# Eight PSUM banks in one pool, products by single token tiles, and a new order of work on every engine, in a four-layer block on one core

## The chip, the cores and the metric

The kernel runs on one core of a Trainium2 chip. The metric is the device time of one execution in microseconds, less is better. The core has five engines that run side by side, each through its own list of instructions in order: TensorE (PE), VectorE (DVE), ScalarE (ACT), GpSimd (POOL) and SyncE (SP, which issues most of the DMAs here). They wait for each other on semaphores only.

## What is computed

Eight batches (B = 8) of 512 tokens with 256 channels, in float32, go through four residual layers, each of which normalizes its input and its output:

```python
x = x + layernorm(attention(layernorm(x)))     # latent attention, 16 heads, causal softmax
x = x + layernorm(ffn0(layernorm(x)))          # 1024 hidden, relu squared, weights made ternary
x = x + layernorm(mixer(layernorm(x)))         # cos and sin waves, running sums over tokens
x = x + layernorm(ffn1(layernorm(x)))          # 1024 hidden, relu
...
scores = (q @ k.T + q_rope @ k_rope.T) / scale # attention, for each head
attn = softmax(causal(scores)) @ v
...
re_k, im_k = cos(k_val * theta), sin(k_val * theta)          # mixer
num_re, num_im = cumsum(p_w * re_k), cumsum(p_w * im_k)      # over the tokens
y = silu(sums over M of (num_re, num_im) / cumsum(p_w) times the query parts)
```

The batches are independent of each other.

## The kernel before

The work is cut into **items**: an item is a step of one batch, such as one attention score tile or one hidden group of a dense layer. Four chains of items say what is done in which sequence.

- Chain **a** is the attention, batch after batch. After the projections (`q`, `k`, `v` and others) come 40 units. Unit n has an item `S` (two to eight matmuls of scores into one PSUM bank, L948), then on DVE the mask and row maximum or sum (L1439), on ACT the exponential (L1203), an item `T` on PE (four transposes, L956), a copy of these out of PSUM by ACT (L1210) or DVE, and after certain units an item `PV` (the product with v, L974). After each ten units ACT copies the PV sum out (L1215) and PE transposes it (`OT`, L983); then `attnT` and the output product `out` (L883).
- Chain **d** is the dense work: the first feed-forward layer (`fxT`, `fc`, `fproj`), the mixer's input products (`zxT`, `z`, `query`, `total`), the mixer's output product (`oout`), the second feed-forward layer (`gxT` transposes L865, `gc` L873, `gproj` L883), with the norms between them (sums of squares L1146, scaling L1137, residual sums L1359).
- Chain **m** is the mixer: `turn` (L1261 on ACT in the first and last batch), `frac` (L1507), `fold`, `cos`, `sin` (L1266, L1270, L1273), `scan` (L1516, a running sum along 512 tokens), `mix` (L1525), and on PE `gather` (L1042), which adds up what eight mixes left; then `gate` and `silu`.
- Chain **p** prepares weights once, while attention 0 runs (L1095 and L1101 on PE, L1301 on ACT).

Dense work and mixers of earlier batches are spread between the attention units of later ones. Where they stand is written out by hand, for each engine, in the table `MERGE`: a string such as `a34 p a24` takes 34 items of chain a, one of p, 24 of a. Each engine runs its items in exactly that order and stops at the first one whose data or bank is not there.

Every product goes into one of the eight PSUM banks, and PE may fill a bank only when the last result in it has been copied out ("drained"). `plan_banks` gives each result a bank: chain a goes round the banks 0, 1, 2 (with five banks for the S, T and OT of batch 0), chain d round 4, 5, 6; PV always adds up in bank 3 (the signal `o_copied` frees it), `gather` always in bank 7.

```python
last[chain] = (last[chain] + 1) % 3 if chain == "a" else 4 + (last[chain] - 3) % 3
```

So an S tile waits for the bank that was filled three fills of chain a earlier.

Of the kernel before, what the change touches and what calls it, by code (L numbers as in the profile page):

```python
# [13 lines left out]
P = 128  # L14
# [53 lines left out]
def attention_items(b):  # L68
# [17 lines left out]
    items += ["attnT"] + ["norm+"] * after + ["out", ("ystats", 0), ("ystats", 1)] + ["xT+"] * after + [("sum", 0), ("sum", 1)]  # L86
    return steps(b, items)


def first_dense_items(b):  # L90

    return steps(b, [("fc", g) for g in range(HC)] + [("fproj", 0), ("fystats", 0), ("fsum", 0), ("zstats", 0), ("znorm", 0), ("fproj", 1),
                     ("fystats", 1), ("zxT", 0), ("fsum", 1), ("zstats", 1), ("znorm", 1), ("zxT", 1), ("z", 2), "weights", ("z", 0), "ratio", ("z", 1), ("query", 0), ("query", 1), "total", "rates",
                     ("query", 2), ("query", 3)])


def second_dense_items(b):

    return (steps(b, ["oout", ("oystats", 0), ("oystats", 1), ("osum", 0), ("osum", 1), ("gstats", 0), ("gstats", 1), ("gnorm", 0),
                       ("gxT", 0), ("gnorm", 1), ("gxT", 1)] + [("gc", g) for g in range(HC)]) + head_items(b + 2) +  # L100
            steps(b, [("gproj", 0), ("gystats", 0), ("gsum", 0), ("gproj", 1), ("gystats", 1), ("gsum", 1)]))
# [43 lines left out]
def chains():  # L145

    dense = head_items(0) + first_dense_items(0) + steps(0, [("late", n) for n in range(3)]) + head_items(1)
    for b in range(1, B):
# [31 lines left out]
    "act":  # L180
# [43 lines left out]
def merged(engine):  # L224
# [7 lines left out]
    for c, items in left.items():  # L232
        assert next(items, None) is None, (engine, c)
    return order


def turn_on_act(b):
    return b in (0, B - 1)

# [1458 lines left out]
```

## Time and profile before

| | before |
|---|---|
| median of 3 runs | 1407.12 us (1404.32 to 1527.14) |
| span of the profiled execution | 1405.9 us; its whole time is not listed apart from the span |
| PE busy | 1216.6 us, 87% |
| DVE busy | 1089.1 us, 77% |
| ACT busy | 1052.2 us, 75% |
| POOL busy | 333.9 us, 24% |
| mean granted TensorE clock | 0.936 |

The span is the time from the first to the last instruction of one execution. Busy is what an engine worked; the ends of pipelined matmuls are modelled, so that neighbouring matmuls overlap in the rows and a short wait behind one can be hidden. The rows speak of tiles by the program's names: `ps` is PSUM, `work` the shared scratch buffer, `xnd` a normalized input of chain d. A note such as `[1.09 <-ACT work L1210]` at a row's end says that the engine stood idle for 1.09 us before it, until ACT's instruction of line 1210 had ended.

### The profile page before, as it was taken

To read this page: it belongs to the slowest core of one execution; us is meant where nothing else is said; L and a number is where in the kernel's file an instruction comes from. 1 tells how busy PE (TensorE), PEld (TensorE's weight loads), DVE (VectorE), ACT (ScalarE), POOL (GpSimd) and SP (SyncE) were. 2 spreads that over 40 slices of the span, in tenths; PEclk is the share of its full clock that TensorE was granted. 3 is DMA by queue.
4 is the path that set the end of the run, shared out by engine and by line. 5 is a ranking of instruction groups with operands and counts; after the bars stand their busy time and mean duration, and the time that the engine had idled before them with its cause. 6 is when DMAs were issued, how large, how long until landed. Compare 5 with 4: busy or idle time off the path is not lost.

```text
span 1405.9 us, 23146 instructions
## 1 busy us (share of the span) xinstructions
PE 1216.6 (87%) x8060; PEld 778.2 (55%) x8060; DVE 1089.1 (77%) x2259; ACT 1052.2 (75%) x2103; POOL 333.9 (24%) x317
## 2 busy tenths in 40 slices
PE   5889885999899988998799989999899988977347
PEld 2575653465556754675556755666566655534224
DVE  3683388788788979889788989898688988887830
ACT  4675788797959878797859888788949887458522
POOL 3944110520133102320124112310133110510101
PEclk9799996999999999999999999999999999998669
DMA  8504141514142123521333041523151140031100
GB/s 254 113 9 102 27 130 42 115 31 116 46 102 72 23 75 88 126 46 41 98 91 82 24 128 28 132 44 103 38 120 38 26 131 28 23 96 50 37 0 15
DMA packets 72084, 101.65 MB, mean 72 GB/s; under 512 B 10640, under 2 KB 44064, under 8 KB 71968
## 3 DMA queue, kind: packets, MB, share of 16 engines
q1 hardware_dynamic: 71968, 100.16, 27.3%
q8 instruction: 66, 1.08, 0.3%
q14 instruction: 50, 0.41, 0.1%
HBM read 74.44 MB, written 25.69 MB: 71 GB/s over the span
## 4 chain that ended last, share of the span: by engine, by line
PE 54%; DVE 16%; ACT 16%; issue 6%; POOL 5%; SPq 1%; DMA 1%; POOLq 0%; DVEq 0%; ACTq 0%
PE ps L873 19%; PE ps L883 15%; PE ps L956 5%; DVE work L1516 4%; ACT work L1203 4%; PE ps L1042 4%; DVE work L1439 3%; PE ps L974 3%; PE ps L948 3%; ACT work L1210 3%; DVE work L1507 2%; ACT xnd L1146 2%; DVE work L1525 2%; PE ps L865 1%; DVE work L1394 1%
## 5 line engine op out<-in xcount | busy, mean ns | idle before, releaser
L1516 DVE TENSOR_TENSOR_SCAN work<-work 128x512 f32<-128x512 f32 x256 | 313.1, 1255 | 39.5 <-ACT work L1270 37.8
L1203 ACT ACTIVATE work<-work 128x384 f32<-128x384 f32 (+3 forms) x512 | 264.4, 559 | 54.6 <-DVE work L1439 52.7
L1439 DVE CUSTOM_DVE_ANT_0 work<-ps,work 128x384 f32<-128x384 f32 (+3 forms) x512 | 228.0, 486 | 90.8 <-PE ps L948 87.0
L752 POOL TENSOR_TENSOR later_norms<-later_norms,singles 128x2 f32<-128x2 f32 x112 | 97.0, 867 | 768.9 <-ACT xnd L1146 465.4
L956 PE MATMUL ps<-ident,work 128*128 128x128 f32 x1280 | 203.4, 285 | 21.4 <-DVE work L1439 10.2
L956 PEld LDWEIGHTS ps<-ident,work 128*128 128x128 f32 x1280 | 151.8, 145 | 84.5 <-issue 35.3
L1210 ACT COPY work<-ps 128x512 f32<-128x512 f32 x300 | 169.9, 573 | 7.8 <-PE ps L956 7.3
L1525 DVE TENSOR_TENSOR work<-work 128x1024 f32<-128x1024 f32 x128 | 160.0, 1250 | 4.3
L948 PE MATMUL ps<-work 96*128 96x384 bf16 (+3 forms) x512 | 124.1, 310 | 38.7 <-ACT work L1210 32.1
L873 PE MATMUL ps<-led_xTd,wf 128*128 128x512 f32 x256 | 120.3, 621 | 3.9 <-issue 3.9
L873 PE MATMUL ps<-led_xTd,wfc 128*128 128x512 f32 x256 | 118.0, 596 | 0.0
L883 PE MATMUL ps<-wpr,hid 128*128 128x256 f32 x512 | 115.4, 385 | 2.5 <-POOL hid L772 2.5
L883 PE MATMUL ps<-wf,hid 128*128 128x256 f32 x512 | 114.8, 385 | 0.8 <-issue 0.8
L883 PEld LDWEIGHTS ps<-wf,hid 128*128 128x128 f32 x512 | 98.7, 194 | 15.9 <-issue 2.5
L883 PEld LDWEIGHTS ps<-wpr,hid 128*128 128x128 f32 x512 | 97.4, 193 | 17.2 <-POOL hid L772 3.6
L1507 DVE SCALAR_TENSOR_TENSOR work<-work,smalls 128x512 f32<-128x512 f32 x128 | 95.2, 785 | 6.4 <-ACT work L1261 4.8
L772 POOL TENSOR_TENSOR hid<-hid 128x512 f32<-128x512 f32 x64 | 79.8, 1259 | 84.6 <-ACT hid L1225 84.5
L1266 ACT ACTIVATE work<-work 128x1024 f32<-128x1024 f32 x64 | 67.1, 1055 | 40.3 <-DVE work L1507 40.1
L974 PE MATMUL ps<-work 128*32 128x128 f32 x2560 | 94.8, 288 | 0.0
L1042 PE MATMUL ps<-work,sel 128*32 128x512 f32 x512 | 67.2, 646 | 31.7 <-DVE work L1525 31.6
L948 PEld LDWEIGHTS ps<-work 96*128 96x128 bf16 x512 | 42.7, 99 | 93.2 <-ACT work L1210 43.1
L873 PEld LDWEIGHTS ps<-led_xTd,wf 128*128 128x128 f32 x256 | 49.4, 199 | 62.2 <-issue 62.1
(176 smaller groups left out, 1950.7 us busy)
## 6 DMA issues: line engine op xcount, KB each, us to landing
work<-values SPq DMA_DIRECT2D x64, 256.0 KB, 3.1
work<-ratios SPq DMA_DIRECT2D x64, 256.0 KB, 3.2
scratch<-work SPq DMA_DIRECT2D x32, 384.0 KB, 4.7
work<-scratch SPq DMA_DIRECT2D x64, 192.0 KB, 3.9
work<-scratch SPq DMA_DIRECT2D x64, 128.0 KB, 4.2
x_in<-x SPq DMA_DIRECT2D x8, 512.0 KB, 6.7
work<-scratch SPq DMA_DIRECT2D x64, 64.0 KB, 4.3
values<-work SPq DMA_DIRECT2D x16, 256.0 KB, 3.2
```

What stands on the lines that cost most here:

```text
L873: i = mm(dst, l, r, start=j == 0, stop=j == len(pairs) - 1)
L883: i = mm(ps[:, bank(b, name), t * D:(t + 1) * D], lhs[:, j, tt * P:(tt + 1) * P], rhs[:, j, :], start=j == 0, stop=j == n_k - 1)
L948: i = mm(out_of(b, name)[:, at:at + nk], stack[0:SROWS, hg % 2, 0, j, qt * P:(qt + 1) * P], stack[0:SROWS, hg % 2, 1, j, 0:nk], start=True ...
L956: i = tr(ps[:, bank(b, name), t * P:(t + 1) * P], sc[:, n % 4, t * P:(t + 1) * P], ident[:])
L974: i = mm(ps[32 * j:32 * j + 32, PV, qt * P:(qt + 1) * P], v_all[:, v0:v0 + 32], pt[:, (hg * UNITS + u) % 6, at + t * P:at + (t + 1) * P], ...
L1042: i = mm(ps[l * W:(l + 1) * W, bank(b, f"mem{quad}"), :], sel[:], ring[:, at, m, :], start=half == 0 and m == 0, stop=half == 1 and m == M ...
L1203: i = s_.activation(part_of, part_of, ACT.Exp, scale=-1.0, bias=nmax[:, row:row + 1])
L1210: s_.copy(pt[:, n % 6, 0:nk], out_of(b, name)[:, 0:nk]).then_inc(*drains(b, name))
L1439: i = v_.tensor_tensor_reduce(sc[:, n % 4, at:at + nk], out_of(b, name)[:, at:at + nk], base_of(qt), -SCORE_SCALE, BIG, ALU.add, ALU.min, ...
L1507: i = v_.scalar_tensor_tensor(ring[:, SIN_HALF[r], m, :], kvr[:, slot, :], turns[:, r, m:m + 1], whole[:, COS_HALF[r], m, :], ALU.mult, AL ...
L1516: v_.tensor_tensor_scan(ring[:, at, m, :], pwr[:, slot, :], ring[:, at, m, :], 0.0, ALU.mult, ALU.add).then_inc(*scanned.one)
L1525: v_.tensor_tensor(both, both, qc[:, half * MH:(half + 1) * MH], ALU.mult).then_inc(*mixed.one)
```

## The change

No arithmetic changes: the same matmuls, copies, scans and DMAs are issued. Three things move.

1. All eight banks form one pool. A table of digits, one for each bank fill, gives the banks in PE's order of filling; PV sums and gather sums take banks from the pool like everything else. `filled` and `drained` are counted apart, since PV and gather signal their end by signals of their own; `o_copied` is gone.
2. `out`, `fproj`, `oout` and `gproj` each become four items of one token tile (`token_out`) in place of one or two items; two tiles still share a bank, which the first of them waits for and the second marks as filled.
3. The table `MERGE` is a new one for all five engines.

```diff
-    items += ["attnT"] + ["norm+"] * after + ["out", ("ystats", 0), ("ystats", 1)] + ["xT+"] * after + [("sum", 0), ("sum", 1)]
+    items += ["attnT"] + ["norm+"] * after + token_items("out", 0) + [("ystats", 0)] + token_items("out", 1) + [("ystats", 1)]
...
+def token_items(item, half):
+    return [(item, 2 * half), (item, 2 * half + 1)]
...
 MERGE = {
     "pe":
-        "a5 p a3 p a6 p4 a34 p a24 p a31 p3 a6 p a p a p a p a p a5 d a2 d a2 d a4 d6 a3 d a6 d a3 d a6 d a12 "
+        "a2 p a4 p a3 p2 a p a p a27 p a3 p a4 p a26 p a p a11 p2 a13 p a p a7 p a19 d a2 d2 a4 d6 a3 d a9 d a2 "
...
+BANKS = """
+0123450123450132450132450132401534025430243502435124035241324512435214302154321042310234120345201342
...
 def plan_banks():
-    last = {"a": 2, "d": 6, "first": 2}
...
+    place, uses, fills, banks = {}, [0] * 8, [0] * 8, iter("".join(BANKS.split()))
+    for chain, b, item, n in order_of("pe"):
+        for name in names_of(item, n) if chain != "p" else ():
+            k = int(next(banks))
+            uses[k] += 1
+            fills[k] += item not in ("PV", "gather")
+            place[b, name] = (k, uses[k], fills[k])
...
-            def tokens_out(b, tag, half, lhs, rhs, n_k):
-                name = f"{tag}{half}"
-                may_fill(pe, b, name)
-                for t in range(2):
-                    tt = 2 * half + t
...
+            def token_out(b, tag, tt, lhs, rhs, n_k):
+                name = f"{tag}{tt // 2}"
+                if tt % 2 == 0:
+                    may_fill(pe, b, name)
...
+                if tt % 2:
+                    i.then_inc(*fills(b, name))
...
                     if k == 0:
-                        need(pe, o_copied, b, hg)
+                        may_fill(pe, b, f"PV{hg}")
...
-                    need(pe, o_copied, b, n + 1)
+                    is_drained(pe, b, f"PV{n}")
...
-                    s_.copy(osb, ps[:, PV, :]).then_inc(*o_copied.one)
+                    s_.copy(osb, out_of(b, f"PV{n // len(SUMS)}")).then_inc(*drains(b, f"PV{n // len(SUMS)}"))
```

Between two uses of a bank, counted in fills of any bank, the median goes from 4 to 7 for S, from 4 to 7 for T, from 4 to 6 for OT and from 3 to 8 for `gc`; it goes from 27 to 7 for PV and from 66 to 8 for `gather`. The lines of the new kernel stand 10 to 12 further down (S L960, T L968, OT L995, gather L1053, the L1146 sums L1156).

PE's list around the second OT of batch 3, before: S are the rows of L948, T those of L956, OT L983, and `exped` says that the exponential of the unit is there.

```order
L948 MATMUL ps<-work 128x384 [waits bank2_drained]
L948 MATMUL ps<-work 128x128
L956 MATMUL ps<-ident,work 128x128 [waits exped,bank0_drained]
L956 MATMUL ps<-ident,work 128x128 x3
L983 MATMUL ps<-ident,work 128x128 [waits o_copied,bank1_drained]
L983 MATMUL ps<-ident,work 128x128 x3
L948 MATMUL ps<-work 128x384 [waits bank2_drained]
L948 MATMUL ps<-work 128x128
L956 MATMUL ps<-ident,work 128x128 [waits exped,bank0_drained]
L956 MATMUL ps<-ident,work 128x128 x3
L948 MATMUL ps<-work 128x256 [waits bank1_drained]
L948 MATMUL ps<-work 128x256
```

The same place of PE's list in the new kernel (S L960, T L968, gather L1053, OT L995):

```order
L960 MATMUL ps<-work 128x384 [waits bank2_drained]
L960 MATMUL ps<-work 128x128
L968 MATMUL ps<-ident,work 128x128 [waits exped,bank3_drained]
L968 MATMUL ps<-ident,work 128x128 x3
L1053 MATMUL ps<-work,sel 32x512 [waits mixed,bank0_drained]
L1053 MATMUL ps<-work,sel 32x512 x7
L995 MATMUL ps<-ident,work 128x128 [waits bank4_drained,bank6_drained]
L995 MATMUL ps<-ident,work 128x128 x3
L960 MATMUL ps<-work 128x384 [waits bank5_drained]
L960 MATMUL ps<-work 128x128
L968 MATMUL ps<-ident,work 128x128 [waits exped,bank2_drained]
L968 MATMUL ps<-ident,work 128x128 x3
```

The sequence of S, T and OT is nearly the same, but each now waits for one of seven banks in place of three, and the gather for bank 0 in place of its own bank 7.

ACT's list at the end of attention 4, from the mixer output's sums of squares (`xnd<-ps`, batch 2) to the copies of `gxT` (L1130), before:

```order
L1146 ACTIVATE xnd,later_norms<-ps,singles 128x256 x2
L1266 ACTIVATE work<-work 128x1024
L1146 ACTIVATE xnd,later_norms<-ps,singles 128x256 x2
L1125 COPY xTa<-ps 128x512 x2
L1146 ACTIVATE xnd,later_norms<-x,singles 128x256 x4
L1137 ACTIVATE xnd<-x,later_norms 128x256 x2
L1266 ACTIVATE work<-work 128x1024
L1137 ACTIVATE xna<-x_in,first_norms 128x256 x4
L1146 ACTIVATE x,later_norms<-ps,singles 128x256 x4
L1130 COPY led_xTd<-ps 128x2x256
L1137 ACTIVATE xnd<-x,later_norms 128x256 x2
```

The same place of ACT's list in the new kernel (L1156 sums of squares, L1147 scaling, L1140 `gxT` copy, L1213 exponentials, L1220 and L1225 copies of the attention):

```order
L1156 ACTIVATE xnd,later_norms<-ps,singles 128x256 x2
L1156 ACTIVATE xnd,later_norms<-x,singles 128x256 x2
L1213 ACTIVATE work<-work 128x256 x2
L1220 COPY work<-ps 128x512 x4
L1156 ACTIVATE xnd,later_norms<-x,singles 128x256 x2
L1147 ACTIVATE xnd<-x,later_norms 128x256 x2
L1225 COPY work<-ps 128x512
L1276 ACTIVATE work<-work 128x1024
L1140 COPY led_xTd<-ps 128x2x256
L1147 ACTIVATE xnd<-x,later_norms 128x256 x2
```

The sums of squares of `oout` now stand among the attention's last exponentials, and the second scaling (the last `xnd<-x` row) follows the first `gxT` copy; before, it stood behind the next batch's norm (`xna<-x_in`) and the sums of squares of `out` (`x,later_norms<-ps`).

ACT's list at the start of the last batch's mixer, before: L1261 are the turns, L1146 and L1137 the norm of batch 6's second feed-forward layer, L1266 folds, L1270 cosines.

```order
L1261 ACTIVATE work<-work,smalls 128x512 x2
L1146 ACTIVATE xnd,later_norms<-ps,singles 128x256 x4
L1261 ACTIVATE work<-work,smalls 128x512 x2
L1146 ACTIVATE xnd,later_norms<-x,singles 128x256 x4
L1137 ACTIVATE xnd<-x,later_norms 128x256 x2
L1266 ACTIVATE work<-work 128x1024 x2
L1130 COPY led_xTd<-ps 128x2x256
L1137 ACTIVATE xnd<-x,later_norms 128x256 x2
L1270 ACT_TABLE_LOAD
L1270 ACTIVATE work<-work,singles 128x1024
L1130 COPY led_xTd<-ps 128x2x256
```

The same place of ACT's list in the new kernel (L1271 turns, L1276 folds, L1280 cosines, L1283 sines, L1260 a query copy):

```order
L1271 ACTIVATE work<-work,smalls 128x512 x8
L1276 ACTIVATE work<-work 128x1024 x2
L1280 ACT_TABLE_LOAD
L1280 ACTIVATE work<-work,singles 128x1024 x2
L1260 COPY work<-ps 128x512
L1156 ACTIVATE xnd,later_norms<-ps,singles 128x256 x4
L1283 ACTIVATE work<-work 128x1024 x2
L1276 ACTIVATE work<-work 128x1024 x2
L1280 ACTIVATE work<-work,singles 128x1024 x2
L1283 ACTIVATE work<-work 128x1024 x2
L1156 ACTIVATE xnd,later_norms<-x,singles 128x256 x2
```

All turns, two folds and two cosines now stand ahead of the sums of squares of batch 6, which stood between the turns before.

Some places are not printed here. On DVE at the start of the first mixer (batch 1's attention), unit 39's L1439 stood behind eight scans and three mixes and now stands ahead of the first scan; on ACT the waves there moved ahead, between units 33 and 37. On PE, the last preparation items stood in a row after unit 39 of attention 0, around `attnT` and `out`; now all but one stand between its units, and on ACT one preparation item (L1301) has moved ahead of the first query copy.

## Rows read from the trace of the kernel before

**Rows 1.** Page, part 1: busy us, share of the span, instructions.
```profile
PE 1216.6 (87%) x8060; PEld 778.2 (55%) x8060; DVE 1089.1 (77%) x2259; ACT 1052.2 (75%) x2103; POOL 333.9 (24%) x317
```

**Rows 2.** Windows: stretch, us; busy PE PEld DVE ACT POOL; clock, DMA, GB/s.
```profile
100.00:262.00 162.00, 132.55 (x937) 87.72 (x935) 99.33 (x244) 124.50 (x254) 33.71 (x39) 0.92 0.27 70
262.00:1025.00 763.00, 712.08 (x4908) 456.86 (x4910) 647.65 (x1373) 629.26 (x1261) 164.74 (x160) 0.97 0.29 75
1025.00:1150.00 125.00, 119.27 (x894) 78.99 (x895) 109.83 (x238) 98.25 (x198) 27.91 (x24) 0.97 0.32 80
1150.00:1345.00 195.00, 135.49 (x520) 79.30 (x517) 164.33 (x178) 118.75 (x210) 36.29 (x32) 0.83 0.15 48
```

**Rows 3.** Waits of PE, 250 to 1150 us: total us, times, longest us.
```profile
PE ps L948 <- ACT work L1210: 11.3, 20, 1.3
PE ps L865 <- ACT xnd L1137: 11.2, 5, 4.9
PE ps L956 <- DVE work L1439: 8.3, 16, 1.6
PE ps L956 <- ACT work L1210: 6.4, 12, 1.0
PE ps L983 <- ACT work L1210: 6.0, 7, 1.1
```

**Rows 4.** Timeline of PE, batch 3: start, us, instruction, count, idle before.
```profile
489.23 0.38 PE L948 MATMUL ps<-work 96*128 96x256 bf16 x2
489.45 0.60 PE L956 MATMUL ps<-ident,work 128*128 128x128 f32 x4
...
504.41 0.66 PE L983 MATMUL ps<-ident,work 128*128 128x128 f32 x4 [1.09 <-ACT work L1210]
```

**Rows 5.** Timeline of ACT at the end of attention 4.
```profile
688.87 0.89 ACT L1137 ACTIVATE xnd<-x,later_norms 128x256 f32<-128x256 f32 x2
...
694.47 0.92 ACT L1137 ACTIVATE xnd<-x,later_norms 128x256 f32<-128x256 f32 x2
```

**Rows 6.** Timeline of PE at the same place.
```profile
695.44 1.12 PE L865 MATMUL ps<-ident,xnd 128*128 128x128 f32 x4 [4.91 <-ACT xnd L1137]
```

**Rows 7.** Waits of DVE, 250 to 1150 us.
```profile
DVE work L1439 <- PE ps L948: 40.1, 50, 3.6
DVE work L1516 <- ACT work L1270: 28.5, 12, 5.4
```

**Rows 8.** Timeline of PE in the first mixer.
```profile
231.71 0.61 PE L948 MATMUL ps<-work 96*128 96x256 bf16 x2 [11.67 <-ACT work L1210]
```

**Rows 9.** Timeline of DVE at the same place.
```profile
218.61 2.34 DVE L1516 TENSOR_TENSOR_SCAN work<-work 128x512 f32<-128x512 f32 x2 [0.91 <-ACT work L1270]
...
232.36 0.42 DVE L1439 CUSTOM_DVE_ANT_0 work<-ps,work 128x256 f32<-128x256 f32 x1 [0.44 <-PE ps L948]
```

**Rows 10.** Timeline of ACT at the start of the last mixer.
```profile
1262.27 1.33 ACT L1261 ACTIVATE work<-work,smalls 128x512 int32<-128x512 f32 x2
...
1269.51 1.99 ACT L1266 ACTIVATE work<-work 128x1024 f32<-128x1024 f32 x2
...
1272.79 1.28 ACT L1270 ACT_TABLE_LOAD   x1
1274.08 1.15 ACT L1270 ACTIVATE work<-work,singles 128x1024 f32<-128x1024 f32 x1
```

**Rows 11.** Timeline of DVE at the same place.
```profile
1275.27 2.34 DVE L1516 TENSOR_TENSOR_SCAN work<-work 128x512 f32<-128x512 f32 x2 [5.96 <-ACT work L1270]
```

**Rows 12.** Waits of PE, 1150 to 1256 us.
```profile
PE ps L865 <- ACT xnd L1137: 11.8, 4, 4.5
```

**Rows 13.** Timeline of PE after attention 0: first and last of four.
```profile
101.01 1.90 PE L1101 MATMUL ps<-work 128*128 128x256 f32 x8
...
111.41 1.90 PE L1101 MATMUL ps<-work 128*128 128x256 f32 x8
```

**Rows 14.** Timeline of ACT in the prologue: one preparation instruction.
```profile
27.18 1.06 ACT L1301 ACTIVATE wpr<-work 128x1024 f32<-128x1024 f32 x1
```

More of the change, by code:

```diff
@@ L234, in merged @@
     return order
+def merged(engine):
+    return order_of(engine)
 def turn_on_act(b):
     return b in (0, B - 1)
-def plan_banks():
-    place, uses = {}, {}
-    def use(b, name, bank):
-        uses[bank] = uses.get(bank, 0) + 1
-        place[b, name] = (bank, uses[bank])
-    last = {"a": 2, "d": 6, "first": 2}
-    def names(item, n):
-        pairs = {"xT": "xT", "attnT": "aT", "out": "y", "oout": "oout"}
-        if item in pairs:
-            return [pairs[item] + "0", pairs[item] + "1"]
-        if item in ("ckv", "qr", "kr", "total"):
-            return [item]
-        if item in ("q", "k", "v", "base", "S", "T", "OT", "fxT", "fc", "fproj", "zxT", "gxT", "gc", "gproj"):
-            return [f"{item}{n}"]
-        if item == "query":
-            return [f"q_{n}"]
-        return [f"z{n}" if n < RH else "zs"] if item == "z" else []
-    for chain in "ad":
-        for b, item, n in chains()[chain]:
-            for name in names(item, n):
-                if chain == "a" and b == 0 and item in ("S", "T", "OT"):
-                    last["first"] = (last["first"] + 1) % 5
-                    use(b, name, (0, 1, 2, 4, 5)[last["first"]])
-                    continue
-                last[chain] = (last[chain] + 1) % 3 if chain == "a" else 4 + (last[chain] - 3) % 3
-                use(b, name, last[chain])
-    for b in range(B):
-        use(b, "mem0", 7), use(b, "mem1", 7)
-    return place, uses
@@ new lines, in names_of @@
+def names_of(item, n):
+    if item in ("xT", "attnT"):
+        return [item + "0", item + "1"]
+    if item in ("out", "fproj", "oout", "gproj", "gather"):
+        return [f"{item}{n // 2}"] * (n % 2 == 0)
+    if item == "PV":
+        return [f"PV{n // len(SUMS)}"] * (n % len(SUMS) == 0)
+    if item in ("ckv", "qr", "kr", "total"):
+        return [item]
+    if item in ("q", "k", "v", "base", "S", "T", "OT", "fxT", "fc", "zxT", "z", "query", "gxT", "gc"):
+        return [f"{item}{n}"]
+    return []
@@ L277 @@
+def plan_banks():
+    place, uses, fills, banks = {}, [0] * 8, [0] * 8, iter("".join(BANKS.split()))
[5 more added lines that the diff above has]
+            place[b, name] = (k, uses[k], fills[k])
+    assert next(banks, None) is None
+    return place, uses, fills
 class Signal:
@@ L440, in sandwich_kernel @@
         ps = ctx.enter_context(nc.psum_tensor("ps", [P, 8, 512], F32))
-        PV = 3
-        filled = {k: signal(f"bank{k}_filled", 0, 1, n) for k, n in bank_uses.items() if k != 7}
-        drained = {k: signal(f"bank{k}_drained", 0, 1, n) for k, n in bank_uses.items()}
+        filled = [signal(f"bank{k}_filled", 0, 1, n) for k, n in enumerate(bank_fills)]
+        drained = [signal(f"bank{k}_drained", 0, 1, n) for k, n in enumerate(bank_uses)]
         x_loaded = signal("x_loaded", 1, 16)
@@ L551, in may_fill @@
         def may_fill(pe, b, name):
-            i, n = place[b, name]
+            i, n, _ = place[b, name]
             need(pe, drained[i], 0, n - 1)
@@ L874, in product @@
                 i.then_inc(*fills(b, name))
-            def tokens_out(b, tag, half, lhs, rhs, n_k):
-                name = f"{tag}{half}"
-                may_fill(pe, b, name)
-                for t in range(2):
-                    tt = 2 * half + t
-                    for j in range(n_k):
-                        i = mm(ps[:, bank(b, name), t * D:(t + 1) * D], lhs[:, j, tt * P:(tt + 1) * P],
-                               rhs[:, j, :], start=j == 0, stop=j == n_k - 1)
-                i.then_inc(*fills(b, name))
+            def token_out(b, tag, tt, lhs, rhs, n_k):
+                name = f"{tag}{tt // 2}"
+                if tt % 2 == 0:
+                    may_fill(pe, b, name)
+                for j in range(n_k):
+                    i = mm(ps[:, bank(b, name), tt % 2 * D:(tt % 2 + 1) * D], lhs[:, j, tt * P:(tt + 1) * P],
+                           rhs[:, j, :], start=j == 0, stop=j == n_k - 1)
+                if tt % 2:
+                    i.then_inc(*fills(b, name))
             xa_c = [xTa[:, c, :] for c in range(DC)]
@@ L1030, in do @@
                 if item == "query":
-                    product(b, f"q_{n}", out_of(b, f"q_{n}"),
+                    product(b, f"query{n}", out_of(b, f"query{n}"),
                             [(wqc[:, n // MH, c, n % MH, :], xd_c[c]) for c in range(DC)])
@@ L1041, in do @@
                             at = (COS_HALF, SIN_HALF)[half][quad * RL + l]
-                            i = mm(ps[l * W:(l + 1) * W, bank(b, f"mem{quad}"), :], sel[:], ring[:, at, m, :],
+                            i = mm(ps[l * W:(l + 1) * W, bank(b, f"gather{quad}"), :], sel[:], ring[:, at, m, :],
                                    start=half == 0 and m == 0, stop=half == 1 and m == MH - 1)
```

87 lines of the change are left out of this document (51 added, 36 removed), and 80 rows, old and new, of the table MERGE.

## The prediction

> **What bounds the kernel now.** I read the page's busy shares first, then the windows that cut the span by stage, then who waits for whom in each, then single places in the timeline. PE is busy for 87% of the span, DVE for 77%, ACT for 75% [rows 1]. That average mixes stages. In the long middle (262 to 1025 us), where every batch's attention runs beside older batches' dense work and mixers, PE shows 712.08 of 763 us, DVE 647.65 (85%), ACT 629.26 (82%) [rows 2]. PE bounds it, but the two others have only 115 and 134 us to spare in 763, each in an order of its own. In the last mixers (1150 to 1345) DVE leads with 164.33 of 195 us and PE is down to 135.49 [rows 2]; an idle PE costs nothing there.
>
> What stops PE in the middle? Between 250 and 1150 us the bank waits are an S that waits for ACT's copy (11.3 us, 20 times), a T for DVE (8.3, 16) or ACT (6.4, 12), an OT for ACT (6.0, 7): 32.0 us in 55 waits. Next is a data wait, the transposes gxT behind ACT's norm, 11.2 us in 5 [rows 3]. The waits are short, 1.6 us at most among the banks'. Each hides a little more: an S starts 0.22 us before the T behind it, but its row shows 0.38 us [rows 4], so where PE stops behind such a row some 0.16 us of the stop are drawn as busy. 55 times that is 9 us. So the waits that the change can reach in the middle are 32 + 9 + 11 = 52 us. That the banks' waits are really for banks is seen in the list: S waits for nothing but a bank and, at a few units, a load.
>
> **Part 1, the pool and the new order in the middle.** The pool removes no instruction. It lets a copy lie 7 fills back in place of 4 for S and T. A fill takes PE 0.22 us (that S, start to start) to 0.60 (that T) [rows 4], so three more fills give a copy some 1.2 us more, about as much as the longest waits here [rows 3]. Most of the 41 us in bank waits should go by that alone. What is late next is the data: an exponential (T waits for it) that ACT does in order, behind DVE's L1439. DVE itself waits 40.1 us for S [rows 7], in 50 places; that wait is the other side of the same ring, so an S that comes earlier makes DVE's part earlier too, and with it the exponential. This speaks for a gain that is kept. Against it: the spare time of DVE and ACT (115 and 134 us of 763) shrinks one for one with the span, and a 40 us shorter middle would have DVE at 90%. From 11.2 us of gxT waits I take the printed place as an example. ACT scales the first half at 688.87, then does the next batch's norm and the sums of `out`, and only at 694.47 the second [rows 5], for which PE stands 4.91 us [rows 6]. In the new list the sums of `oout` come among the last exponentials and the second scaling before that norm, so most of this wait ends. Of 52 us I keep about two thirds, since a few places will wait for data instead: **33 us**. Bounds: 5 (nearly all passes on to data waits) and 52 (all kept).
>
> **Part 2, the start of the first mixer.** DVE put eight scans ahead of unit 39's mask step: they start at 218.61, and the step is done at 232.36 [rows 9]. Its exponential and the T copies are behind ACT's waves, and PE stands 11.67 us for a copy of ACT [rows 8]. Now the waves go ahead of unit 37 and the DVE step ahead of the scans. The stall doesn't vanish whole: the waves now delay the exponentials of units 34 to 37 instead, and the first scan is no earlier. About half stays: **6 us**, bounds 0 and 10.
>
> **Part 3, weight preparation.** Four groups of eight matmuls, 101.01 to 111.41 us, stand on PE between the end of attention 0 and the next batch, 1.90 us each by the row [rows 13]: some 7 us. Three of the four now fill gaps inside attention 0, where PE waits for others. But ACT takes one more preparation instruction (1.06 us and its readout [rows 14]) ahead of the first query copy, on the way to the first S, and the items inside the attention can hold an S back. **2 us**, bounds -2 and 6.
>
> **Part 4, the last mixer.** This stage is a chain turn, frac, fold, cos, scan. Before, ACT's third pair of turns ends at 1263.6; the sums of squares and scalings of batch 6 come in between, and the first cos starts at 1274.08 [rows 10], DVE idling 5.96 us for it [rows 11]. In the new list there are, behind the turns (the fourth pair follows the third at once and ends at 1264.9) two folds (1.99 us), the table load (1.28) and the cosine (1.15): the first scan at about 1269.3 in place of 1275.27, 6.0 us earlier. The next waves also move up, but `osum` and later copies now stand between scans, so I count **5 us** at the mixer's end. From there to the end of the kernel the instructions are the same and in series. Ahead of it PE waits 11.8 us for norms between 1150 and 1256 [rows 12] in a stretch where DVE has some 15% to spare; a quarter of it, **3 us**. Bounds of the part: 0 and 17. PE's new place for the gathers there (gather 2 behind all of `gproj`) can be 1 or 2 us late, but only the last gather is on the path.
>
> **Part 5, the split products.** Four items of one token tile issue the same matmuls as before; the bank is claimed at the first of two and released at the second. I take zero for the split by itself: no semaphore is added that PE waits for. If another product comes in between, a bank is held longer, which the pool has room for; 1 us either way.
>
> **A rule against it.** In the middle, with 55 bank waits of at most 1.6 us, the granted clock is 0.97; in the stretch with the 11.67 us stall it is 0.92 [rows 2, 8]. A mean of 0.97 is 6% of the time at 1.2 GHz and the rest at 2.4, 0.92 is 16%. So here long stops go with a low clock, and short ones hardly. The Trainium skill, "TensorE: Matmul & The Clock Gate", section "A second HAM failure mode: psum-queue depth-cycling", says that a kernel that cycles its results through the PSUM banks can micro-idle so often that the clock swings between its two levels. By that rule a pool of eight, cycled through by everything, would be the dearer form; the rows of this kernel, which cycles through three banks already at 0.97, do not bear it out.
>
> **The sum.** 33 + 6 + 2 + 5 + 3 = 49 us off 1405.9 gives a span of 1357; the median lies 1.2 us above the profiled span, so **1358 us**. All low bounds together (5 + 0 - 2 + 0 - 1) would give 1405, all high ones (52 + 10 + 6 + 17 + 1) 1321.
>
> **Rivals.** (1) *The waits pass on.* PE freed from bank waits waits for exponentials, norms and mixes, since DVE and ACT are the ones that are late to copy. For it: 85% and 82% busy, in fixed orders, and the waits of DVE for the cosine (28.5 us [rows 7]), which no bank removes. Against it: DVE's 40.1 us of waits for S. It gives 10 to 20 us from parts 2 and 4 and nearly none from part 1: 1385 to 1402, say **1393**. (2) *Slower: the lost private banks.* Before, a PV sum that ACT copied late or a gather that DVE gated late held only bank 3 or 7, whose next use came 27 or 66 fills on. Now the next user is 7 or 8 fills away and is mostly an S or T, so a late copy stops PE and all behind it. There are 32 PV sums and 16 gathers, 48 places. The OT waits, for copies of the same engine, average 0.86 us (6.0 in 7) [rows 3]; at 49 / 48 = 1.02 us in each place the whole gain is eaten, and from 1.6 us on (77 us against 49) the kernel is 2% slower: **1435**. It needs each gate to be late, and DVE's mixer work does run late at some places; against it, whoever placed a bank had the order of its drain before them, and seven fills are about 3 us. (3) *The clock.* If the cycling lowers the middle's clock from 0.97 to 0.92, another 10% of 763 us runs at half speed, 38 us lost: 49 - 38 = 11 gained, **1396**. The page named above would lead here; 0.97 in the middle speaks against it. (4) *The pool does nothing*, because an old bank's last reader is late by more than four fills in any case: this is rival 1 in its result.
>
> **How the numbers follow.** Forecast (1325 to 1382) 0.64; rival 1, with 4, 0.21; rival 3 0.04; rival 2 0.09; the rest lies above 1407 by less than 2%, 0.02. A measurement of this kernel tells about 2% from no change, that is 1379 and 1435. Most of the forecast's case is below 1379; a few hundredths of it and rivals 1 and 3 fall within 2%. Faster 0.63, same 0.28, slower 0.09. The range that leaves out no more than 2 in 10 runs from 1322, the high bounds, to 1398, which takes in most of rivals 1 and 3.
>
> **What will show it.** Part 1: in the new profile the bank waits of S, T and OT (on L1210 and L1439's lines) between the first mixer and the last attention come to under 12 us from 32, PE is over 95% busy there, and DVE's wait for S falls below 25 us. If they fall but waits for exponentials, norms or gathers rise by as much, rival 1 holds. Rival 2 shows as S or T waiting for the PV copy (L1225) or the gate (L1540). Part 2: no wait over 6 us of PE at the first mixer. Part 4: the first scan of the last mixer starts within 3 us of DVE's last frac before it. The forecast is wrong if the middle's DVE is the bound: then PE's share there falls although the bank waits are gone.

## The result and the profile after

The changed kernel takes 1387.93 us (median of 4 runs, 1383.91 to 1389.70), before 1408.01 beside it: 0.9864 of before, 95% interval 0.9837 to 0.9891 (one execution of before, at 1527 us, was a slow one and is outside this comparison). That is 20 us, where 49 were forecast: faster, but within 2%. The profiled execution, the fastest of the four, has a span of 1382.1 us, 23.8 less than before's.

The page of the new kernel, part 1 and the last rows that answer to [rows 1]:

```profile
span 1382.1 us, 23204 instructions
PE 1194.7 (86%) x8060; PEld 775.0 (56%) x8060; DVE 1103.5 (80%) x2259; ACT 1054.4 (76%) x2111; POOL 346.8 (25%) x317
```

Its windows. They stand 12 to 25 us earlier than those of [rows 2], and the first is 13 us shorter:

```profile
250.00:1000.00 750.00, 696.47 (x4890) 453.47 (x4891) 659.07 (x1375) 634.20 (x1271) 179.15 (x161) 0.98 0.30 77
1000.00:1125.00 125.00, 119.94 (x833) 77.56 (x832) 114.87 (x235) 100.63 (x200) 30.41 (x28) 0.99 0.31 75
1125.00:1320.00 195.00, 142.79 (x631) 86.11 (x629) 169.85 (x195) 121.13 (x220) 34.68 (x30) 0.86 0.16 50
```

PE's busy share in the middle is 93%, as before. The granted clock there is 0.98 (0.97). So the stage got no denser on PE, and its clock did not fall.

Where did the 23.8 us come from? The program has a good milestone, the product `kr` on PE, once for each batch. These are PE's timeline rows of it for batches 0, 1, 2 and 7, first before, then after:

```profile
26.59 1.07 PE L919 MATMUL ps<-work,wkr 128*32 128x256 f32 x16
...
121.74 1.07 PE L919 MATMUL ps<-work,wkr 128*32 128x256 f32 x16
...
262.47 1.07 PE L919 MATMUL ps<-work,wkr 128*32 128x256 f32 x16
...
1024.92 1.07 PE L919 MATMUL ps<-work,wkr 128*32 128x256 f32 x16
```

```profile
31.45 1.07 PE L931 MATMUL ps<-work,wkr 128*32 128x256 f32 x16
...
128.79 1.07 PE L931 MATMUL ps<-work,wkr 128*32 128x256 f32 x16
...
259.11 1.07 PE L931 MATMUL ps<-work,wkr 128*32 128x256 f32 x16
...
1012.63 1.07 PE L931 MATMUL ps<-work,wkr 128*32 128x256 f32 x16
```

| stretch | before | after | difference | forecast |
|---|---|---|---|---|
| start to batch 1's `kr` | 121.7 | 128.8 | +7.1 | -2 |
| to batch 2's (first mixer) | 140.7 | 130.3 | -10.4 | -6 |
| to batch 7's (the middle) | 762.4 | 753.5 | -8.9 | most of -33 |
| to the end | 381.0 | 369.5 | -11.5 | -8 and the rest of -33 |

The middle is where the forecast lies off. PE's waits there, to be held against [rows 3]:

```profile
PE ps L877 <- ACT xnd L1147: 17.4, 15, 3.1
PE ps L986 <- ACT work L1220: 7.0, 13, 1.0
PE ps L968 <- ACT work L1213: 5.8, 8, 1.2
PE ps L1053 <- DVE work L1535: 3.9, 4, 1.7
PE ps L894 <- POOL hid L784: 3.3, 3, 2.2
...
PE ps L968 <- DVE work L1449: 0.8, 1, 0.8
```

The first five rows and one further down are shown. An S that waits for ACT's copy is gone from the list, and a T that waits for DVE's drain is down from 8.3 us to 0.8. In their place stand data: the gxT transposes behind ACT's norm (17.4 in place of 11.2), PV behind the copies of the probabilities (7.0), T behind the exponential (5.8), the gather behind the last mix (3.9), `gproj` and `fproj` behind POOL's squares (3.3). Of bank waits there remain 2.4 us of an S behind a drain by DVE and some 3 us in waits of less than 1. The rest went almost one for one into data waits: all of PE's waits add up to 58.0 us before (250 to 1150 us) and to 57.6 after (250 to 1125).

So what are the 8.9 us of the middle? These are the windows from batch 2's to batch 7's `kr`, first before, then after:

```profile
262.47:1024.92 762.45, 711.53 (x4904) 456.78 (x4903) 647.11 (x1373) 628.91 (x1260) 164.19 (x160) 0.97 0.29 75
259.11:1012.63 753.52, 700.86 (x4908) 455.84 (x4907) 660.71 (x1377) 636.34 (x1272) 182.44 (x163) 0.98 0.30 76
```

PE's idle time did not fall, 50.9 us before and 52.7 after. Its busy time fell by 10.7 us with the same matmuls. Short stops that the rows draw as busy and the granted clock can both do that; no run here separates them.

### The profile page after: what moved, and what is told of

It reads as the page before. It is cut to its first block, busy times and chain, and to the rows that moved or that the text cites. A ratio compares the mean times of both kernels' runs of the same rounds, so it can differ in the third digit from the quotient of the medians.

```text
span 1382.1 us, 23204 instructions
## 1 busy us (share of the span) xinstructions
PE 1194.7 (86%) x8060; PEld 775.0 (56%) x8060; DVE 1103.5 (80%) x2259; ACT 1054.4 (76%) x2111; POOL 346.8 (25%) x317
## 4 chain that ended last, share of the span: by engine, by line
PE 37%; ACT 23%; DVE 22%; issue 9%; POOL 5%; DMA 2%; SPq 1%; DVEq 0%; POOLq 0%; ACTq 0%
PE ps L885 12%; PE ps L894 10%; DVE work L1526 7%; PE ps L968 4%; ACT work L1213 4%; ACT xnd L1156 3%; DVE work L1449 3%; PE ps L986 3%; ACT work L1220 3%; PE ps L1053 2%; PE ps L960 2%; DVE work L1517 2%; ACT work L1280 2%; POOL later_norms L764 2%; DVE work L1535 2%
## 5 line engine op out<-in xcount | busy, mean ns | idle before, releaser
L1526 DVE TENSOR_TENSOR_SCAN work<-work 128x512 f32<-128x512 f32 x256 | 318.5, 1278 | 38.5 <-ACT work L1280 35.7
L1213 ACT ACTIVATE work<-work 128x384 f32<-128x384 f32 (+3 forms) x512 | 266.4, 564 | 46.0 <-DVE work L1449 45.1
L764 POOL TENSOR_TENSOR later_norms<-later_norms,singles 128x2 f32<-128x2 f32 x112 | 100.8, 903 | 689.4 <-ACT xnd L1156 387.0
L1449 DVE CUSTOM_DVE_ANT_0 work<-ps,work 128x384 f32<-128x384 f32 (+3 forms) x512 | 223.6, 484 | 49.7 <-PE ps L960 47.3
L968 PE MATMUL ps<-ident,work 128*128 128x128 f32 x1280 | 198.9, 280 | 26.8 <-ACT work L1213 21.1
L968 PEld LDWEIGHTS ps<-ident,work 128*128 128x128 f32 x1280 | 149.7, 144 | 76.9 <-issue 51.2
L1220 ACT COPY work<-ps 128x512 f32<-128x512 f32 x300 | 172.0, 580 | 0.4 <-PE ps L968 0.2
L960 PE MATMUL ps<-work 96*128 96x384 bf16 (+3 forms) x512 | 123.1, 307 | 10.9 <-DMA work<-scratch 8.3
L894 PE MATMUL ps<-wpr,hid 128*128 128x256 f32 x512 | 119.7, 393 | 10.4 <-POOL hid L784 10.4
L894 PE MATMUL ps<-wf,hid 128*128 128x256 f32 x512 | 119.3, 395 | 4.4 <-ACT hid L1296 3.6
L894 PEld LDWEIGHTS ps<-wpr,hid 128*128 128x128 f32 x512 | 99.6, 197 | 26.5 <-POOL hid L784 12.1
L894 PEld LDWEIGHTS ps<-wf,hid 128*128 128x128 f32 x512 | 101.5, 200 | 21.3 <-ACT hid L1296 4.4
L784 POOL TENSOR_TENSOR hid<-hid 128x512 f32<-128x512 f32 x64 | 83.6, 1320 | 89.4 <-ACT hid L1235 89.4
L1276 ACT ACTIVATE work<-work 128x1024 f32<-128x1024 f32 x64 | 67.4, 1063 | 36.4 <-DVE work L1517 36.2
L1053 PE MATMUL ps<-work,sel 128*32 128x512 f32 x512 | 65.7, 634 | 31.0 <-DVE work L1535 29.1
L986 PEld LDWEIGHTS ps<-work 128*32 128x32 f32 x2560 | 68.2, 112 | 35.4 <-issue 28.0
```

The lines of the kernel that those rows point to most:

```text
L764: g_.tensor_tensor(rstds[chain][:, tokens], spreads[chain][:, tokens], power[:, tokens], ALU.pow).then_inc(*rstd.one)
L894: i = mm(ps[:, bank(b, name), tt % 2 * D:(tt % 2 + 1) * D], lhs[:, j, tt * P:(tt + 1) * P], rhs[:, j, :], start=j == 0, stop=j == n_k - 1)
L960: i = mm(out_of(b, name)[:, at:at + nk], stack[0:SROWS, hg % 2, 0, j, qt * P:(qt + 1) * P], stack[0:SROWS, hg % 2, 1, j, 0:nk], start=True ...
L968: i = tr(ps[:, bank(b, name), t * P:(t + 1) * P], sc[:, n % 4, t * P:(t + 1) * P], ident[:])
L986: i = mm(ps[32 * j:32 * j + 32, bank(b, f"PV{hg}"), qt * P:(qt + 1) * P], v_all[:, v0:v0 + 32], pt[:, (hg * UNITS + u) % 6, at + t * P:at ...
L1213: i = s_.activation(part_of, part_of, ACT.Exp, scale=-1.0, bias=nmax[:, row:row + 1])
```

## The experiments

All times are medians, and a ratio is to before on the same chip. The column "middle" is from batch 2's to batch 7's `kr` row in the one profiled execution of each; two executions of one kernel differ by up to 7.5 us in all (e1_stats_first, 1380.10 to 1387.64). Three of the runs, the change, e1 and e5, have the same orders and banks in the middle, and theirs are 753.5, 754.2 and 760.5. So middles that differ by some 7 us or less are alike, and the change's own 8.9 us are hardly clear of that. In e5's, PE is busy for 709.2 us at a clock of 0.97, in the change's for 700.9 at 0.98.

| run | time | ratio, interval | middle |
|---|---|---|---|
| before | 1408.01 | 1 | 762.4 |
| the change | 1387.93 | 0.9864 (0.9837 to 0.9891) | 753.5 |
| e1_stats_first | 1385.76 | 0.9856 (0.9831 to 0.9882) | 754.2 |
| e2_pool_alone | 1393.95 | 0.9922 (0.9904 to 0.9940) | 755.1 |
| e3_private | 1415.23 | 1.0063 (1.0041 to 1.0085) | 781.4 |
| e4_less_pe | 1372.68 | 0.9773 (0.9743 to 0.9803) | 755.4 |
| e4_less_dve | 1365.75 | 0.9724 (0.9693 to 0.9755) | 744.5 |
| e4_less_act | 1377.02 | 0.9804 (0.9765 to 0.9842) | 745.5 |
| e5_old_prologue | 1378.32 | 0.9809 (0.9787 to 0.9831) | 760.5 |
| e6_before_less_pe | 1389.88 | 0.9877 (0.9848 to 0.9906) | 763.0 |
| e6_less_dve_act | 1353.97 | 0.9622 (0.9594 to 0.9650) | 737.7 |
| e6_less_all | 1324.87 | 0.9415 (0.9388 to 0.9442) | 731.1 |
| e7_more_pe | 1485.56 | 1.0577 (1.0514 to 1.0640) | 809.1 |
| e7_before_more_pe | 1513.47 | 1.0775 (1.0731 to 1.0820) | 820.5 |

My theory after the result: the waits passed on (rival 1), since PE is not what holds the middle. Its rivals: the new orders lost what the pool gained, or PE is the bound and the gain went elsewhere.

### The pool without the new orders

```diff
 # the new kernel with before's item lists and its MERGE; on PE the four token tiles stand in a row, as unsplit
+    return split(order) if engine == "pe" else order
 BANKS = """
-0123450123450132450132450132401534025430243502435124035241324512435214302154321042310234120345201342
+0123450123450123450123450123405124031402341024310543210435143054130451324501345214532415342150423154
 ...
```

> Before's orders on all five engines and its unsplit products, but all eight banks in one pool (each fill takes the bank that had been empty longest in the trace of before). Theory (the waits pass on: PE's bank waits turn into data waits in these orders too): the 32 us of bank waits between 250 and 1150 us fall under 10, the waits of PE there for exponentials, copies and norms rise by 15 or more, and the time falls by no more than 10 us: 1397 to 1408. Rival A (the bank waits were the price, and the new orders gave the gain back): 1365 to 1385. Rival B (the banks never mattered): 1405 to 1410 with the waits unchanged.

10.9 us came off, a little over the theory's 10: the median lies 3 us below its range, and 9 above rival A's. The waits do what the theory said. PE's waits in the middle of this run (T is L983, PV L1001, the gxT transposes L892):

```profile
PE ps L892 <- ACT xnd L1162: 20.4, 11, 4.9
PE ps L1001 <- ACT work L1235: 7.7, 11, 1.9
...
PE ps L983 <- ACT work L1228: 2.5, 5, 1.1
...
PE ps L975 <- ACT work L1235: 0.5, 1, 0.5
```

S (L975) waits 0.5 us for ACT's copy in place of 11.3, and gxT 20.4 in place of 11.2. The middle is 755.1 us, alike to the full change, so the new orders add nothing there that these runs can tell. Elsewhere they do: against this run the full change has 9.7 us less in the first mixer (130.3 us for 140.0), 5.5 less behind the last `kr` (369.5 for 375.0) and 8.9 more up to batch 1's `kr` (128.8 for 119.9).

### The new orders without the shared banks

```diff
 BANKS = """
-0123450123450132450132450132401534025430243502435124035241324512435214302154321042310234120345201342
+0124501245012450124501245012543015420514251042510254310542154025410524150234102540125014205140523145
 ...
```

> The new orders and items, but PV sums always in bank 3 and gather sums always in bank 7, all else in a pool of six. In the schedule of the new kernel's trace 94 fills would then come before their bank is drained, by 77 us in sum. Theory (the new orders live on the pool): slower by 15 to 60 us, 1403 to 1448, with bank waits of S and T back above 25 us in the middle. Rival (the gain is the orders' alone, banks have slack): 1386 to 1395.

It took 1415.23 us, 27 more than the change and 0.6% more than before. The middle grew by 28 us, and the bank waits came back spread thin. The largest rows in which PE waits for a bank in this run:

```profile
PE ps L960 <- DVE work L1439: 5.7, 2, 4.7
...
PE ps L960 <- DVE work L1449: 2.3, 6, 1.0
...
PE ps L968 <- ACT work L1220: 1.8, 3, 1.0
PE ps L960 <- ACT hid L1235: 1.8, 3, 1.1
```

That is 12 us listed and not the 25 expected. Half of the 28 us is no listed wait: between the `kr` rows PE's idle time is 66.4 us (52.7 in the change) and its busy time 715.0 (700.9) with the same matmuls. Still, the new orders live on all eight banks. The prediction's rival 2 had it the wrong way round: lending banks 3 and 7 to everyone costs nothing (no S or T waits for the PV copy or the gate in the new profile), while keeping them private costs these orders 27 us. The new orders with before's whole bank rule were not run.

### What holds the middle: less work on each engine

Three kernels leave out half of some products or waves on one engine; the waits and the rest of the work are the same.

```diff
-                    token_out(b, "fproj", n, hid, wpr, HC)
+                    token_out(b, "fproj", n, hid, wpr, HC // 2)        # e4_less_pe, gproj too
-                    v_.tensor_tensor(both, both, qc[:, half * MH:(half + 1) * MH], ALU.mult).then_inc(*mixed.one)
+                    v_.tensor_tensor(both[:, 0:1], both[:, 0:1], qc[:, half * MH:half * MH + 1], ALU.mult).then_inc(*mixed.one)   # e4_less_dve
-                    s_.activation(sin, sin, ACT.Sin, scale=TWO_PI).then_inc(*sin_waved.one)
+                    s_.activation(sin[:, 0:1], sin[:, 0:1], ACT.Sin, scale=TWO_PI).then_inc(*sin_waved.one)     # e4_less_act, cos too
```

> The new kernel, with half of each fproj and gproj product left out on TensorE (four of eight matmuls per token tile): 6.9 us of TensorE's work per batch, some 33 us of it between the second and the last batch's key products (753.5 us in the new kernel). Theory (no engine alone binds the middle; PE, VectorE and ScalarE, in their fixed orders, hold each other up by data waits): that stretch gets shorter by 12 to 25 us, about half of what is left out, and PE's waits there grow from 53 to 60 us or more. Rival (PE binds it and the waits are noise): by 30 us or more. Rival (VectorE binds it): by less than 8.

> The new kernel, with half of each of the 128 mix products left out on VectorE: 0.6 us each, 9.9 us per batch, some 50 us between the second and the last batch's key products. Theory (three engines hold each other up): that stretch gets shorter by 10 to 25 us with PE's waits down from 53 to 40 or less. Rival (VectorE binds it): by 35 us or more. Rival (PE binds it): by less than 5.

> The new kernel, with half of each of the 128 cosine and sine activations left out on ScalarE: 0.5 us each, some 8.3 us per batch, 42 us between the second and the last batch's key products. Theory (three engines hold each other up): that stretch gets shorter by 8 to 20 us, as ScalarE's copies, exponentials and norms come earlier. Rival (ScalarE binds it): by 30 us or more. Rival (PE binds it): by less than 5.

The cut on PE moved the middle by nothing: 755.4 us against 753.5. Its window between the two `kr` rows:

```profile
259.68:1015.11 755.43, 657.41 (x4620) 407.54 (x4619) 659.22 (x1376) 636.96 (x1272) 184.66 (x163) 0.95 0.30 76
```

There are 288 fewer matmuls in it than in the new kernel's. One takes 0.22 us from start to start, as this row of the new kernel shows (11.82 / 54), so 63 us of work are gone, about twice the 33 that the expectation had counted:

```profile
1304.84 11.82 PE L894 MATMUL ps<-wf,hid 128*128 128x256 f32 x54
```

PE's busy time fell by 43.5, with the granted clock down from 0.98 to 0.95. All of that became idle time, 98.0 us in place of 52.7, more than the 60 that the theory asked for. These rows (250 to 1125 us) show two of the waits that grew, the first from 17.4 us, the second from 1.3:

```profile
PE ps L877 <- ACT xnd L1147: 39.6, 20, 8.1
...
PE ps L960 <- DMA work<-scratch: 10.2, 3, 7.5
```

My theory's 12 to 25 us was too much here; by this run alone the rival "VectorE binds it" had won. What the run gained lies behind the middle: from batch 7's `kr`, at 1015.11, to the end of its span, 1371.5, it is 356.4 us in place of 369.5. The cuts on DVE and ACT took 36.9 and 30.1 us off their busy time in the middle, less than the 50 and 42 expected. They moved it by 9.0 and 8.0 us, the first a little under the theory's range, the second at its low edge, and both hardly clear of the noise. No single engine binds: a DVE that did would have given 35 or more.

Was that so before the change? The same cut in the kernel before, and the two lighter cuts together, and all three:

> The kernel before, with half of each fproj and gproj product left out on TensorE, the same cut that moved the new kernel's middle (second to last key product) by nothing, 753.5 to 755.4 us. Theory now (TensorE did not bind the middle before the change either, it only was the busiest; so taking waits from it could not pay): the middle stays within 8 us of 762.4. Rival (before, PE and its bank waits were the bound, and the change moved the bound elsewhere): 30 us or more shorter, as some 62 us of TensorE's work in it go.

> The new kernel, with half of each mix product left out on VectorE and half of each cosine and sine on ScalarE, the two cuts that alone shortened the middle by 9.0 us (of 40 cut) and 8.0 us (of 33). Theory A (VectorE and ScalarE hold the middle in turn, each covering for the other): together more than the sum, 25 to 40 us shorter. Theory B (fixed orders and the path from one engine to the next hold it, each cut only trims a few places): about the sum, 14 to 20 us. Rival (TensorE is next in line right behind): 8 to 12 us.

> The new kernel with all three cuts (half of fproj and gproj, of the mixes, of the cosines and sines). Theory B (fixed orders and the path between engines): the middle within 8 us of the run without the TensorE cut. Rival (with the two others lighter, TensorE is what binds): 20 us or more shorter than that run.

Before's middle stayed as well: 763.0 against 762.4. There the time went back into the waits that the change was to remove: the bank waits of [rows 3] add up to 56.5 us in place of 32.0, over the same window. Two of their rows in this run:

```profile
PE ps L948 <- ACT work L1210: 29.6, 30, 3.1
...
PE ps L956 <- DVE work L1439: 12.1, 22, 1.6
```

DVE and ACT together give 15.8 us, about the sum of the two (17.0), and PE's cut on top 6.6 more, which is within the noise. So some 130 us of work less on three engines shorten the middle by 22. No engine's load holds it. What is left by exclusion is the path from one engine to the next in the fixed orders; no run shows this path itself, and the loads on it (S behind a DMA, above) were not varied.

Is PE far from the bound, then? Two kernels do half of each `fproj` and `gproj` product twice:

```diff
-                for j in range(n_k):
+                first = n_k // 2 if tag in ("fproj", "gproj") else 0
+                for r, j in enumerate(list(range(first)) + list(range(n_k))):
```

> The new kernel, with half of each fproj and gproj product done twice on TensorE (four more matmuls per token tile, whose sums are begun anew, so the result is unchanged): some 62 us more of its work in the middle, as much as the cut took away. Theory (TensorE and the two others bind in turn, stretch by stretch, and TensorE's idle time cannot be filled because it lies where data are late): the middle, 753.5 us, grows by 40 us or more although taking as much away gained nothing. Rival (TensorE is well off the bound, its 53 us of waits and the slow clock's share are slack): by less than 20.

> The same addition in the kernel before. Theory: its middle, 762.4 us, grows by 40 us or more, as TensorE is at its bound there in some stretches too. Rival (slack): by less than 20.

The middle grew by 55.6 and 58.1 us for 63 added (288 matmuls). For PE both kernels stand at a knee: a microsecond added costs 0.9, one taken away gives nothing. Only this one size was run, and no run added work to DVE or ACT; in a fixed order they may show the same knee. The window of the run with more work in the new kernel, between its `kr` rows:

```profile
267.72:1076.82 809.10, 761.81 (x5196) 510.26 (x5195) 663.62 (x1377) 637.85 (x1272) 178.87 (x163) 0.98 0.27 71
```

PE is at 94% even where more of its work lengthens the stage, hardly above the 93% of both kernels where taking work off it gives nothing.

### The prologue

```diff
-        "p a30 p9 a6 p2 a20 p9 a16 p3 a13 p2 a39 d2 a16 d2 a3 d a8 d2 a2 d a8 d m4 a9 m2 a2 m2 a2 d2 a2 d a14 m15 "
+        "a p a29 p9 a6 p2 a20 p9 a16 p3 a13 p2 a39 d2 a16 d2 a3 d a8 d2 a2 d a8 d m4 a9 m2 a2 m2 a2 d2 a2 d a14 m15 "
```

The new order of DVE begins with an item of the weight preparation, and the first row after the memory sets shows what it waits for; the statistics of batch 0 follow:

```profile
10.34 0.15 DVE L1573 TENSOR_SCALAR work<-smalls 128x1 f32<-128x1 f32 x1 [8.07 <-DMA mask<-table_mask]
...
10.72 1.41 DVE L1413 BATCH_NORM_STATS2 first_norms<-x_in 128x6 f32<-128x256 f32 x4
```

Before, the statistics started at 4.77 us.

> The new kernel with one item moved on VectorE: batch 0's statistics ahead of the tables item, which in the new order stood first and waited 8.07 us for the mask table's load. Theory (this swap is the prologue's loss): the statistics start 5.95 us earlier and most of it reaches the end, 3.5 us (what is left at the first S, which also waits for a load) to 6 us: 1382 to 1385 us against 1388. Rival (attention 0 is bound by VectorE's preparation work and swallows it): 1387 to 1389.

The rival held: 0.9856 is 0.9864 within the intervals. Batch 1's `kr` came at 125.6, 3.2 us earlier, but S0 then waited 10.3 us for its load in place of 6.9, and the profiled first mixer gave 1.5 of it back. So the late statistics were at most half of the loss.

```diff
 # new MERGE, items of chains p and a in before's sequence on PE, ACT and DVE; PE's first words:
-        "a2 p a4 p a3 p2 a p a p a27 p a3 p a4 p a26 p a p a11 p2 a13 p a p a7 p a19 d a2 d2 a4 d6 ..."
+        "a5 p a3 p a6 p4 a34 p a24 p a31 p3 a6 p a p a p a4 p a p a7 d a2 d2 a4 d6 ..."
```

> The new kernel, with the weight preparation's items put back to before's places among attention 0's items on TensorE, VectorE and ScalarE; banks and all later orders as in the new kernel. Theory (the preparation's new places cost the 7 us that the first attention lost, of which the tables item alone was not the whole): batch 1's key product starts at 121 to 123 us as before, in place of 128.8, and the time is 6 to 7 us less, 0.981 to 0.982 of before. Rival (the loss is made up or given back in the next batches, as when only the tables item was moved): 0.985 to 0.987.

This is the fastest of all that do the whole computation: 1378.32 us, 0.9809. Its `kr` of batch 1 (L894 there):

```profile
121.99 1.07 PE L894 MATMUL ps<-work,wkr 128*32 128x256 f32 x16
```

By the medians putting the preparation back gains 7.7 us (0.9864 to 0.9809), about the 7 that were lost, so its new places cost them. The profiled execution, the slowest of the five, shows the gain at batch 1 but not at the end: its middle is 760.5 us.

## Why the prediction was wrong

**What bounds the kernel now.** The step that failed is "PE bounds it", read from 712.08 us busy in 763. With 63 us less of PE's work the middle of the kernel before stays at 763.0, and its bank waits grow by 24 us. For 63 us either way PE is at a knee, where more costs nearly in full and less gives nothing. I take it that a bank wait that ends is the same to PE as work taken off it; the middle that moved by 9 us at most speaks for it. A busy share of 93% could not tell this; that DVE and ACT had 115 and 134 us to spare in sum said nothing on whether they were early at each place.

**Part 1 (33 us).** The mechanism was right up to its last step. S and T do wait for three banks before, and the pool ends that: the bank rows fell from 32 us to a few, as said. "Of 52 us I keep about two thirds" failed: 33 was forecast, and 8.9 were kept in the profiled execution, 2 in that of e5, which has the same orders there. The named test, waits for exponentials and norms that rise by as much, came out on rival 1's side, and its time of 1393 is nearest to the measured 1388. (Its 10 to 20 us off 1407 make 1387 to 1397; the 1385 to 1402 written there is wider than its terms.) DVE's wait for S did fall below 25 us, so DVE got its input earlier, and the gain still ended at the next late result. DVE's two rows in the new profile, 250 to 1125 us:

```profile
DVE work L1526 <- ACT work L1280: 28.0, 9, 7.3
DVE work L1449 <- PE ps L960: 18.1, 19, 3.4
```

That "an S that comes earlier makes DVE's part earlier too, and with it the exponential" holds at most where DVE waits only for S; its waits for the cosine stayed, 28.0 us against 28.5 [rows 7].

**Part 2 (6 us).** The size was near, 10.4 us, and it is the new orders' (9.7 of it against the pool alone), but the mechanism was not the one given. The long stall is still there, now behind an exponential in place of a copy (compare [rows 8]):

```profile
234.42 1.09 PE L968 MATMUL ps<-ident,work 128*128 128x128 f32 x4 [11.80 <-ACT work L1213]
```

I had said that no wait over 6 us would be left. ACT's waves moved ahead of some exponentials and so stand before others. Which of the shorter waits around it gave the 10.4 us, these runs do not tell.

**Part 3 (2 us).** Wrong in sign: 7.1 us were lost. I priced PE's seven microseconds and one ACT instruction, and did not follow the items on DVE's queue. One now waits 8 us for a table at the very start. By the first words of DVE's two tables there are 20 preparation items between the 30th and the 72nd item of the attention, where before there were 2. e5 shows that the new places cost the loss; it puts them back on PE, DVE and ACT at once, so it does not tell on which of them.

**Part 4 (5 + 3 us).** Right in mechanism for its first term, wrong for its second. From the last `kr` on, a stretch that also holds the last attention, 11.5 us came off. The first scan of the last mixer, to be held against [rows 11]:

```profile
1251.65 2.34 DVE L1526 TENSOR_TENSOR_SCAN work<-work 128x512 f32<-128x512 f32 x2 [2.64 <-ACT work L1280]
```

It starts 239.0 us after batch 7's `kr`, before 250.4. DVE's last frac ends 2.6 us ahead of it, as said. e2 shows that about half of the 11.5 needs no new order: with before's orders the pool alone takes 6.0 us off this stretch (batch 7's `kr` at 1014.98 in a span of 1390.0, so 375.0, against 381.0). The first scan of that run still stands behind the late cosine:

```profile
1259.49 2.34 DVE L1541 TENSOR_TENSOR_SCAN work<-work 128x512 f32<-128x512 f32 x2 [5.96 <-ACT work L1295]
```

That is 244.5 us after its `kr`, so the new orders, in which the turns moved ahead, give the other 5.5, as forecast. The 3 us from norms passed on like the rest: in the stretch of [rows 12] and the same one after, 1137 to 1245 us, gxT's waits fell from 11.8 us to 5.8, and one wait for POOL's squares rose from 2.2 to 7.2. The two rows after:

```profile
PE ps L894 <- POOL hid L784: 7.2, 1, 7.2
PE ps L877 <- ACT xnd L1147: 5.8, 4, 3.4
```

**Part 5 and the rivals.** The split shows no wait of its own, and no run tried it alone. Rival 2 did not come up, rival 3 neither. The Trainium skill, "TensorE: Matmul & The Clock Gate", section "A second HAM failure mode: psum-queue depth-cycling", tells of a bf16 kernel whose cycling through PSUM banks made PE idle briefly so often that its clock swung between two levels; rival 3 took that over to this one. The middle's clock is 0.98 here, 0.97 before and 0.97 with the pool alone, so the runs do not bear it out for this kernel.

**What stays open.** Which places form the path through the middle, and how much of its 8.9 us is the clock's: the chain of work that ended last goes through PE for 37% of the new span (54% before), ACT 23% and DVE 22%, in turns of a few microseconds. No run here took one such turn out.

## What to carry to other kernels

Before pricing a wait on the busiest engine, take some work off that engine and look whether the time falls; when it stays, its waits are likely worth as little, however busy the engine looks. Profile a kernel more than once before a stage's time is read to a few microseconds: here the same orders gave 753.5 and 760.5. In this kernel, with a fixed order on every engine, a resource that was widened turned waits for it into waits for data; such a change pays only where the next late thing is late by less. When an order is replaced, read the first items of every queue against the loads that they wait for: one item that waits for a load held all behind it here, and each stage should be measured by itself, so that a loss in one does not hide in a gain of others.

## What the runs showed of the hardware that was not expected

The granted clock went down with a cut on TensorE: with 63 us of work less in the middle its busy time fell by 43.5 and the clock from 0.98 to 0.95 (a mean over its two levels, 2.4 and 1.2 GHz), while PE's idle share rose from 7% to 13%. The same cut in the kernel before did the same: 41.8 us less busy time, 0.97 to 0.95. DVE was busy 14.4 us longer in the new kernel with the same instructions; the scans took 1278 ns in place of 1255 and POOL's squares (L784) 1320 in place of 1259:

```profile
L1526 DVE TENSOR_TENSOR_SCAN work<-work 128x512 f32<-128x512 f32 x256 | 318.5, 1278 | 38.5 <-ACT work L1280 35.7
...
L784 POOL TENSOR_TENSOR hid<-hid 128x512 f32<-128x512 f32 x64 | 83.6, 1320 | 89.4 <-ACT hid L1235 89.4
```

The two engines may overlap more often now. With before's orders (e2_pool_alone) the means are 1255 and 1264, so it comes with the new orders. With DVE's mixes halved (e4_less_dve) POOL's squares are at 1249 and the scans at 1275, which speaks for the overlap in POOL's part; with all three cuts they are at 1290, so it is not settled.
